# A cross-attention layer with adapters on eight cores: q and k stacks written by the compute engines, part of attention set beside the projections, one step list per engine

### What does this kernel compute?

```python
def _lora_linear(x, W, A, B):
    return x @ W + SCALING * (x @ A @ B)            # SCALING = 2, R = 16
# hidden_states [16, 112, 1024], traces [16, 375, 1024]; NH = 32, NKV = 8, HD = 32
q = _lora_linear(hidden_states, Wq, Aq, Bq)         # 32 heads
k = _lora_linear(traces, Wk, Ak, Bk)                # 8 heads, each shared by 4 query heads
v = _lora_linear(traces, Wv, Av, Bv)
scores = einsum('bhqd,bhtd->bhqt', q, k) / sqrt(HD)
attn = softmax(scores, axis=-1)
context = einsum('bhqt,bhtd->bhqd', attn, v)
out = hidden_states + _lora_linear(context, Wo, Ao, Bo)
```

### Which lines change?

The transfers that filled q_stack and k_stack are gone, and so are the staging tiles. ScalarE writes the high part of four heads' rows straight from PSUM into the stack (32 partitions, two banks at once), VectorE writes the low part, and GpSimd copies the high part to its second place. GpSimd also writes the rows of ones. The q projection is split: its first half of heads comes at the start, then k, and the second half and v are interleaved with the score matmuls and maxima of the first units. The units go (half 0, batch 0), (half 0, batch 1), (half 1, batch 0), (half 1, batch 1). A maximum is taken per head (64 reductions of 375 columns) and not per pair of heads (32 of 750), with three banks in turn. The reciprocals go in 8 pieces of 224 columns, not in 16 of 112. Only the last unit adds its third probability tile in the denominator matmuls; the other three units do it on GpSimd. All x subtractions and eight of the sixteen context subtractions are VectorE's. The output adapter's first product takes both batch elements in one matmul. The order of each engine is written out in a list of its own. The memory layout and the shapes of a few inputs follow.

```diff
-UNITS = [(0, 0), (1, 0), (0, 1), (1, 1)]
+SLOTS = 5
+UNITS = [(0, 0), (0, 1), (1, 0), (1, 1)]
...
+HEADS = JH * RH
+DIRECT = (3,)
+INV_PARTS = 2
 ADDS = [[[(0, 512)], [(512, 1024)]], [[(0, 512)], [(512, 768), (768, 1024)]]]
-VT = NB * TC
-VP = VT // 2
-assert TR * TC == NT and P == JH * HD and ROWS == 2 * NQ and TOK % 2 == 0
-
-
-Q_BANK = 0
-K_BANKS = (6, 4, 5, 7)
-XA_BANK = 4
-FOLD_BANKS = (5, 7, 5, 7, 5, 7, 5, 7)
-V_BANKS = (3, 4, 5)
-NAT_BANKS = ((0, 1), (2, 3))
-M_BANK = NAT_BANKS[1][0]
-S_BANKS = (7, 6)
+WO_POOL = (0, 1, 2, 3)
+CTX_POOL = (1, 3, 5, 7, 9, 11, 13, 15)
...
+PE_ORDER = """
+q*8 fold*2 q*16 xa q fold q*7 fold*2 k xab k*9 fold k*9 fold k*11 fold nat k*2 v*12 nat q*3 nat q nat q*2 nat
+q*3 nat q nat q nat q*4 nat q nat q nat q nat q nat q nat q nat q*2 nat q*6 turn q*3 xab nat*2 v*4 nat score*2
+nat*2 v*10 nat score nat*2 v*2 nat score nat score nat v nat score nat v nat score*2 nat v*2 nat*2 v*2 turn v
+nat*2 score v nat*2 v score nat v nat score v nat v score v*2 nat*3 v score*2 nat*2 v*4 score v nat*2 score nat
+den score*3 nat score turn nat score nat pv score nat*2 pv nat*3 score*2 pv nat*3 score*2 nat score*2 nat*2
+score den score*2 o nat score o*2 nat score pv score turn pv score o score pv o score*2 o score o score den
+score*2 oa score*2 o score*2 pv*2 score*2 pv*3 den o*8 pv o*8 oa o*2 oend o oend o*4 oend o oend
+"""
...
+ACT_ORDER = """
+wqh xh wqh kvab xh wqh*3 xh wqh xh qab xh wqh xh*2 wqh xh ch wqh ch*2 kvh*2 xah ch*3 kvh ch qh kvh qh*2 ch*4 qh
+ch kvh ch*4 kvh kh*3 kvh wqh kh*5 wqh*3 kvh neg mx qh*2 vo qh*2 woh exp*2 woh exp*6 woh neg mx vo woh exp*7 vo
+exp*4 neg exp mx woh exp*7 ath exp*3 vo exp*2 oab exp neg exp mx exp woh exp ath exp*12 woh*2 ath*2 toh
+"""
...
+DVE_ORDER = """
+wql*2 xl*2 wql kvabl xl wql*3 xl*2 wql xl qabl xl*2 wql*2 kva cl kva cl kvl*2 kva xal kva cl*2 kva kvl*2 ql*3 cl
+ql kva kvl cl*2 kva cl kvl kl*3 wql kva kvl kl*5 wql max*2 wql max*11 wql max*3 kvl max*2 ql max ql*3 max*29
+inv*2 max*8 norm max*6 atl inv*2 max*2 norm oabl atl inv*2 wol norm atl wol*3 inv*2 norm atl tol add*5
+"""
...
+POOL_ORDER = """
+one kvabd qabd cl*2 qd cl*4 kd cl*2 qd kd*3 one qd kd*4 qd*5 wol*2 sum1*2 wol sum1*2 sum2*4 wol sum1*4 sum2*4
+sum1*4 sum2*4 oabd sum1*4
+"""
...
+SP_ORDER = """
+x kvab wq x wq*2 x*2 wq qab x c0 wq x*2 wq c0*2 x wq wkv*4 c0*5 wkv*2 c1*4 wkv*2 wq*4 wo*8 oab res out*5
+"""
...
-            def stack_queries(j):
-                for n, src, split in ((0, qs_hi, q_hi_set), (2, qs_hi, q_hi_set), (1, qs_lo, q_lo_set)):
-                    sp.wait_ge(split, 2 * HALVES)
-                    sp.dma_start(qst[n * HD:(n + 1) * HD, j:NKV:JH, :, :, :].bitcast(F32)
-                                 .rearrange("p h r b q -> p h (r b q)"),
-                                 src[j * HD:(j + 1) * HD, :, :, :].bitcast(F32).rearrange("p h r n -> p h (r n)")
-                                 ).then_inc(q_in[j], 16)
-
-            def stack_keys(b, j):
-                c0, c1 = K_COLS[b]
-                sp.wait_ge(k_lo_set, HALVES * (b + 1))
-                for n, src in enumerate((ks_hi, ks_hi, ks_lo)):
-                    sp.dma_start(kst[n * HD:(n + 1) * HD, j:NKV:JH, c0:c1].bitcast(F32),
-                                 src[j * HD:(j + 1) * HD, :, c0:c1].bitcast(F32)).then_inc(k_in[b][j], 16)
...
+                if kind == "one":
+                    if n:
+                        pool.wait_ge(qab_hi, 3)
+                        pool.wait_ge(qab_lo, 2)
+                    pool.memset(kst[n][STK:STM, :, :].bitcast(F32), 1.0).then_inc(ones_row, 1)
...
+                elif kind == "qd":
+                    h, j = n // JH, n % JH
+                    pool.wait_ge(q_hi_set, n + 1)
+                    pool.tensor_copy(qst[h][2 * HD:STK, j, :, :, :].rearrange("p r b q -> p (r b q)"),
+                                     qst[h][0:HD, j, :, :, :].rearrange("p r b q -> p (r b q)")).then_inc(q_dup_set, 1)
+                elif kind == "kd":
+                    b, j = n // JH, n % JH
+                    pool.wait_ge(k_hi_set, n + 1)
+                    pool.tensor_copy(kst[b][HD:2 * HD, j:NKV:JH, :], kst[b][0:HD, j:NKV:JH, :]).then_inc(k_dup_set, 1)
...
+                elif kind == "qh":
+                    h, j = n // JH, n % JH
+                    act.wait_ge(q_done, h + 1)
+                    act.activation(qst[h][0:HD, j, :, :, :].rearrange("p (m r) b q -> p m (r b q)", m=2),
+                                   ps[j * HD:(j + 1) * HD, Q_BANK:Q_BANK + 2, 0:2 * ROWS], ACT.Copy).then_inc(q_hi_set, 1)
+                elif kind == "kh":
+                    b, j = n // JH, n % JH
+                    act.wait_ge(k_done, b + 1)
+                    if b and j == 0:
+                        act.wait_ge(qab_lo, 2)
+                    act.activation(kst[b][0:HD, j:NKV:JH, :], ps[j * HD:(j + 1) * HD, K_BANKS[b]:K_BANKS[b] + 2, 0:NTE],
+                                   ACT.Copy).then_inc(k_hi_set, 1)
...
+                elif kind == "ql":
+                    h, j = n // JH, n % JH
+                    part = lambda row: qst[h][row * HD:(row + 1) * HD, j, :, :, :].rearrange("p (m r) b q -> p m (r b q)", m=2)
+                    dve.wait_ge(q_hi_set, n + 1)
+                    dve.tensor_tensor(part(1), ps[j * HD:(j + 1) * HD, Q_BANK:Q_BANK + 2, 0:2 * ROWS], part(0), ALU.subtract
+                                      ).then_inc(q_lo_set, 1)
+                elif kind == "kl":
+                    b, j = n // JH, n % JH
+                    dve.wait_ge(k_hi_set, n + 1)
+                    dve.tensor_tensor(kst[b][2 * HD:STK, j:NKV:JH, :],
+                                      ps[j * HD:(j + 1) * HD, K_BANKS[b]:K_BANKS[b] + 2, 0:NTE],
+                                      kst[b][0:HD, j:NKV:JH, :], ALU.subtract).then_inc(k_lo_set, 1)
...
+                elif kind == "max":
+                    u, i = n // HEADS, n % HEADS
+                    w = (HEADS + 1) * u + i
                     dve.wait_ge(nat_done, n + 1)
-                    if i == 0 and u >= 2:
+                    if u >= 2:
                         dve.wait_ge(m_turned, u - 1)
-                    bank = NAT_BANKS[n % 2][0]
-                    dve.tensor_reduce(maxima[:, u % 2, 2 * i:2 * i + 2], ps[0:NQ, bank:bank + 2, off:off + NT], AX.X,
-                                      ALU.max).then_inc(max_done, 1)
+                    dve.tensor_reduce(maxima[:, u % 2, i:i + 1], ps[0:NQ, N_BANKS[w % 3], 0:NT], AX.X, ALU.max
...
+            def natural(n):
+                u, i = n // HEADS, n % HEADS
+                h, b = UNITS[u]
+                j, r = i // RH, i % RH
+                if r == 0:
+                    pe.wait_ge(q_lo_set, h * JH + j + 1)
+                    pe.wait_ge(q_dup_set, h * JH + j + 1)
+                    pe.wait_ge(k_lo_set, b * JH + j + 1)
+                    pe.wait_ge(k_dup_set, b * JH + j + 1)
+                pe.matmul(ps[0:NQ, n_bank(u, i), 0:NTE], qst[h][0:STK, j, r, b, :], kst[b][0:STK, h * JH + j, :],
+                          start=True, stop=True).then_inc(nat_done, 1)
```

More of the change, by code:

```diff
@@ L37 @@
 ROWS = NB * NQ
-TOK = NB * NT
 TC = 3
@@ L127, in attention_order @@
[L127 to L166, removed]
@@ L169 @@
-ORDER = attention_order()
+WO_POOL = (0, 1, 2, 3)
+CTX_POOL = (1, 3, 5, 7, 9, 11, 13, 15)
+assert TR * TC == NT and P == JH * HD and ROWS == 2 * NQ
+F_BANKS = (0, 1)
+N_BANKS = (2, 3, 4)
+S_BANKS = (5, 6)
+P_BANK = 7
+XA_BANK = N_BANKS[0]
+FOLD_BANKS = (N_BANKS[1], N_BANKS[2], N_BANKS[1], N_BANKS[2]) + (P_BANK,) * KP
+Q_BANK = F_BANKS[0]
+K_BANKS = (S_BANKS[0], F_BANKS[0])
+V_VISITS = [(0, (0, 1), P_BANK), (0, (2,), P_BANK), (1, (0, 1), F_BANKS[0]), (1, (2,), F_BANKS[1])]
+LAST_PV_BANK = S_BANKS[0]
@@ new lines, with steps @@
+"""
[6 more added lines that the diff above has]
+"""
+def steps(order):
+    seen, out = {}, []
+    for word in order.split():
+        kind, _, count = word.partition("*")
+        for _ in range(int(count or 1)):
+            out.append((kind, seen.setdefault(kind, 0)))
+            seen[kind] += 1
+    return out
@@ L172, in build_program @@
+PE_STEPS = steps(PE_ORDER)
+ACT_STEPS = steps(ACT_ORDER)
+DVE_STEPS = steps(DVE_ORDER)
+POOL_STEPS = steps(POOL_ORDER)
+SP_STEPS = steps(SP_ORDER)
 def build_program():
@@ new lines, in build_program @@
+        assert a2 <= at
+        r_w = at
+        wq_hi, at = place("wq_hi", [P, KC, HW], F32R, r_w)
+        r_wl = at
+        wq_raw, at = place("wq_raw", [P, KC, HW], F32, r_wl)
+        wq_lo, _ = place("wq_lo", [P, KC, HW], F32R, r_wl)
+        ct_hi, ct_raw, ct_lo, r_c = [], [], [], []
+        for b in range(NB):
+            r_c.append(at)
+            tile, at = place(f"ctx_hi{b}", [P, KC, NTE], F32R, at)
+            ct_hi.append(tile)
+            ct_raw.append(place(f"ctx_raw{b}", [P, KC, NTE], F32, at)[0])
+            tile, at = place(f"ctx_lo{b}", [P, KC, NTE], F32R, at)
+            ct_lo.append(tile)
@@ new lines, in build_program @@
+        r_wkv = []
```

(119 more changed lines are left out.)

955 lines of the change are left out of this document (384 added, 571 removed).

### Where does the old version spend its time?

How to read it: one execution, slowest core, us unless ns; L and a number is a source line. 1 busy time by engine, 2 the same in 40 slices (tenths; PEclk the granted TensorE clock), 3 DMA queues, 4 the chain that set the end, 5 groups by cost and what they waited for, 6 DMA issues and landing times.

```text
span 149.8 us, 3057 instructions; the slowest of 8 cores (145.7 to 149.8 us)
## 1 busy us (share of the span) xinstructions
PE 138.5 (92%) x868; PEld 109.9 (73%) x868; DVE 90.8 (61%) x115; ACT 75.7 (51%) x141; POOL 68.1 (45%) x62
## 2 busy tenths in 40 slices
PE   4989999995999999949999999989999999999991
PEld 4889999984999999949998854523567365547870
DVE  0265646549993005664797779886799954757012
ACT  3376569956938120200855787642778574401000
POOL 3042411595544970000003868899669996700000
PEclk9999888999998889996899999977999999999999
DMA  2889999999729987970265929998000000022012
GB/s 77 236 263 267 284 345 287 334 287 285 230 54 196 195 167 182 190 155 15 49 144 122 279 35 266 279 296 215 7 0 4 0 0 0 0 66 61 0 59 64
DMA packets 13630, 22.46 MB, mean 150 GB/s; under 512 B 1816, under 2 KB 9208, under 8 KB 13616
## 3 DMA queue, kind: packets, MB, share of 16 engines
q1 hardware_dynamic: 13328, 22.02, 55.8%
q10 hardware_dynamic: 288, 0.26, 0.5%
HBM read 16.24 MB, written 0.92 MB: 115 GB/s over the span
## 4 chain that ended last, share of the span: by engine, by line
PE 64%; SPq 11%; DVE 6%; DMA 6%; issue 5%; POOL 4%; ACT 1%; DVEq 0%; ACTq 0%
PE ps L512 12%; PE ps L514 12%; PE ps L513 12%; PE ps L608 7%; PE ps L661 7%; PE ps L648 6%; SPq L419 6%; SPq L410 4%; POOL prob_sum L504 4%; DMA wq_raw<-wq 3%; PE ps L680 3%; DMA k_stack<-k_stage_lo 3%; DVE wkv_lo L882 2%; DVE wkv_raw L877 2%; DVE q_stage_lo L911 1%
## 5 line engine op out<-in xcount | busy, mean ns | idle before, releaser
L951 DVE TENSOR_REDUCE maxima<-ps 112x2 f32<-112x750 f32 x32 | 29.3, 937 | 21.1 <-PE ps L608 20.8
L498 POOL TENSOR_TENSOR prob_sum<-probs 125x448 f32<-125x448 f32 x16 | 20.4, 1295 | 28.9 <-ACT probs L854 27.4
L854 ACT ACTIVATE probs<-ps 125x448 f32<-125x448 f32 x48 | 25.0, 542 | 14.1 <-PE ps L648 13.8
L608 PE MATMUL ps<-k_stack,q_stack 96*112 96x376 f32 x64 | 17.8, 360 | 2.8 <-DMA k_stack<-k_stage_lo 1.9
L480 POOL TENSOR_TENSOR ctx_lo<-ctx_raw,ctx_hi 128x376 fp32r<-128x376 f32 (+1 forms) x16 | 16.0, 1032 | 8.5 <-ACT ctx_hi L779 8.3
L512 PE MATMUL ps<-x_hi,wq_hi 128*128 128x224 f32 x64 | 18.7, 292 | 0.5 <-DVE wq_lo L905 0.5
L513 PE MATMUL ps<-x_lo,wq_hi 128*128 128x224 f32 x64 | 18.6, 291 | 0.0
L514 PE MATMUL ps<-x_hi,wq_lo 128*128 128x224 f32 x64 | 18.6, 291 | 0.0
L648 PE MATMUL ps<-q_stack,k_stack 97*125 97x448 f32 x48 | 17.8, 394 | 0.6 <-ACT probs L854 0.5
L905 DVE TENSOR_TENSOR wq_lo<-wq_raw,wq_hi 128x512 fp32r<-128x512 f32 (+1 forms) x17 | 11.6, 685 | 8.6 <-ACT wq_hi L769 8.4
L958 DVE RECIPROCAL inverse<-ps 128x112 f32<-128x112 f32 x16 | 12.1, 814 | 6.9 <-PE ps L680 6.9
(11 more groups left out here) (87 smaller groups left out, 289.9 us busy)
## 6 DMA issues: line engine op xcount, KB each, us to landing
wo_raw<-wo SPq DMA_DIRECT2D x8, 512.0 KB, 7.4
wq_raw<-wq SPq DMA_DIRECT2D x15, 256.0 KB, 7.9
wkv_raw<-wkv SPq DMA_DIRECT2D x8, 256.0 KB, 8.9
q_stack<-q_stage_hi SPq DMA_DIRECT2D x8, 224.0 KB, 3.4
ctx_raw<-ctx_t SPq DMA_DIRECT2D x8, 188.0 KB, 8.8
ctx_raw<-ctx_t SPq DMA_DIRECT2D x8, 187.0 KB, 8.7
x_raw<-x_t SPq DMA_DIRECT2D x8, 112.0 KB, 7.4
q_stack<-q_stage_lo SPq DMA_DIRECT2D x4, 224.0 KB, 3.8
```

The costliest lines, as they stand in the source:

```text
L498: pool.tensor_tensor(prob_sum[:, j, :], probs[:, first % SLOTS, j, :], probs[:, (first + 1) % SLOTS, j, :], ALU.add).then_inc(sum_half, 1)
L608: mm = pe.matmul(ps[0:NQ, NAT_BANKS[n % 2][e], 0:NTE], qst[0:STK, h * JH + j, r, b, :], kst[0:STK, h * JH + j, cols], start=True, stop=True)
L854: act.activation(probs[:, n % SLOTS, j, :], ps[0:TR, S_BANKS[(NS * u + i) % 2], 0:QH], ACT.Exp, scale=SM).then_inc(exp_done, 1)
L951: dve.tensor_reduce(maxima[:, u % 2, 2 * i:2 * i + 2], ps[0:NQ, bank:bank + 2, off:off + NT], AX.X, ALU.max).then_inc(max_done, 1)
```

### How fast was the old version?

| what | value |
|---|---|
| median of 3 runs | 151.21 us (151.04 to 151.26) |
| span of the profiled execution, slowest core | 149.8 us (cores 145.7 to 149.8) |
| TensorE (PE) busy | 138.5 us, 92% |
| VectorE (DVE) busy | 90.8 us, 61% |
| ScalarE (ACT) busy | 75.7 us, 51% |
| GpSimd (POOL) busy | 68.1 us, 45% |
| bytes moved by transfers | 22.46 MB |
| chain that ended last | PE 64%, SPq 11%, DVE 6%, DMA 6%, issue 5%, POOL 4% |

### What was expected?

VectorE's work, grown to about 117 us, was taken to bound the kernel up to the last maximum: 111 us there, plus 14 to the last denominators, plus 20.5 to the end, gave 145.5 us, range 139 to 154.

### What happened to the run time?

New time over old: 1.037, so slower.

The kernel after took 157.72 us (median of 4 runs, 156.42 to 157.97) against 151.24 us for the kernel before on the same chip (median of 4 runs, one more than above). The ratio is 1.037, with a 95% interval of 1.028 to 1.046: slower, by about 5.6 us. A time is the median of all executions, while a ratio leaves out those in which the cores of a die were slowed by a lower granted clock, so the two can differ a little. The time lies outside the forecast range, on the other side of no change.

A forecast was written before the change was run, and what follows sets the result against it.

The forecast's parts named there:

- Step 1: Attention waits for stack transfers until 66.9 us; TensorE, few matmuls in the 83 us after, takes half of q and all v.
- Step 2: VectorE's work over the whole kernel: 91 us become about 117, about 21 us of that after the last maximum.
- The 64 maxima: VectorE's maxima per head: 0.59 us each against 32 of 937 ns, +8 us.
- the longer reciprocals: VectorE's reciprocals: half as many, -2 us.
- The stack rows: VectorE's added subtractions: eight for q of 896 columns, +6 us, and eight for k of 752, +5 us.
- Step 3: Last maximum: VectorE starts at 7 us, so not before 103; with 8 us idle at hand-overs, 111 us.
- Step 4: After the last maximum: turned maximum, its transfer, twelve exponentials of 542 ns and the last sums, 14 us.
- Step 5: From the last denominators to the end: 18.6 us before, 20.5 with 24 output steps left.
- Step 6: First 50 us: VectorE, ScalarE nearly full too, runs behind TensorE's fixed order; 10 us more idle, 155 us; slower 0.29.

### Why was the prediction wrong?

The main cause of the measured loss: VectorE took over the stack rows and the subtractions before the first maximum, 44.1 us of work in the first 54.1 us where it had 28.4 in the first 57.0, and so the first maximum came only 2.9 us earlier although 70 matmuls fewer stood before it. With 11.8 us of VectorE's work in that first stage left out (the low parts of k, half of the context remainders) the kernel took 153.5 us and not 157.7, a ratio of 1.012 in place of 1.037, and all later stages kept their length. With VectorE's maxima halved as well it took 153.3 us against 153.2 for the kernel before. So about 3.8 of the 5.6 us hang on VectorE's work before the first maximum, and even with VectorE relieved twice nothing was won.

The stages show the same when TensorE's own work is taken off. An estimate of that work is the number of matmuls of each shape times the distance at which they start at full clock in these traces (0.111 us for 224 columns, 0.118 for 256, 0.172 for 376, 0.232 for 512, 0.206 for 448 columns of scores, 0.094 for the small ones of v and the denominators). It leaves unfilled, waits and slower clock together, 10.6 us before the first maximum in the kernel before and 14.0 in the kernel after, 8.3 and 11.4 us between the maxima, 7.3 and 8.0 us behind them: 3.4, 3.1 and 0.7 us more, with 1.6 us less work in all. With VectorE's 11.8 us left out the first stage has 10.8 us unfilled, as before. The output matmuls that moved behind the last denominators are therefore work moved and hardly a loss.

**Step 1: attention started late and TensorE had room behind the start.** The prediction read 54 matmuls in 10 us, and 83 us with "few matmuls for their length", as idle time that half of q and all of v could fill. This was the wrong step behind the direction. A matmul of 512 columns starts 0.232 us after the last, one of 224 columns 0.111 us: counts don't compare. Multiplied with such spacings, the matmuls of those 83 us make about 68 us. TensorE's matmuls filled about 81% of the stretch between the maxima before and 80% of it after (36 of 44.5 and 47 of 58.1 us, an estimate from the counts and spacings of both traces): the interleaving put 86 matmuls more into the stretch, and it got 13.6 us longer over the cores. With the second half of q and all of v set ahead of the first maximum again the kernel took 191.3 us, but there TensorE also stood still for 7.7 us and ran at half clock for 27 us between the maxima, so that run doesn't price the filling. The Trainium skill, in Perfetto Trace Analysis, Identifying the Most-Contended Engine, calls the busy share of matmuls no good measure of how near TensorE is to its limit; the trace agrees: between the maxima of the kernel before TensorE reads busy for 43.3 of 46.4 us, 93%, where the estimate gives 36 us of matmuls.

**Step 2: VectorE pays, 91 us become 117.** Direction right, size 6 us too large: 110.9 us were measured. The 64 maxima cost 0.542 us each and not 0.59; by busy time they came to 32.1 us against 29.3, which is 3 us more and not 8, as the slope of 0.93 ns a column, taken from subtractions, had been stretched over a reduction. The low parts of wo, which the prediction left alone, took 5.0 us and not 8.1. Against that, the longer reciprocals saved 0.2 us (12.1 to 11.9) and not 2. The stack rows came nearly as forecast, 8.7 us for q and 7.5 for k: 1.09 us for 896 columns on 32 partitions, where 448 columns on 128 partitions had taken 0.62. These operations on a quarter of the partitions cost nearly as much per column as those on all. The Trainium skill describes VectorE's hardware per lane, one of 128 partitions (VectorE: DVE Perf Modes, First, the fixed hardware budget); the trace agrees, with those two numbers.

**Step 3: the last maximum at 111 us.** It ended at 113.8 us on the profiled core, at 111.8 over the cores. But the reason given, that VectorE's list sets it all the way, held for the first stage only. Between the maxima 11.4 us less for VectorE shortened the stretch by 1.4 us (56.7 and not 58.1). With 7.1 us less for TensorE right behind the first maximum it took 60.0 us, at a halved clock for 6.8 us or more, and with both at once the kernel took 156.5 us. The near number came partly by luck.

**Step 4: 14 us from there to the last denominators.** 17.4 us were measured. The twelve exponentials of the last unit were counted at 542 ns each, 6.5 us. They started from 119.3 to 128.9 us, 9.6 us, since their score matmuls stand in TensorE's list between the weighting by v and output steps. The kernel before shows it too: there the twelve start from 118.3 to 128.7 us.

**Step 5: 20.5 us for the end.** 24.8 us were measured, and this was the term most mis-sized, by 4.3 us of the 12.2 that the forecast missed. The 18.8 us of before hold 16 output steps; 24 were left after. Eight steps of three matmuls at 0.232 us are 5.6 us, and the prediction added 1.9. To put those eight steps ahead of the last denominators cost 4.6 us more (162.3 us): the stage before had no room in the order tried, and in the last stage they had covered the wait for the last unit.

**Step 6: the way to the other side.** It was named as VectorE running behind the fixed order in the first 50 us, with 10 us more idle time and 155 us. The place was right. The idle time was not: VectorE was busy for 9.94, 9.76 and 9.75 of 10 us from 20 to 50 us, its list was full and TensorE was held back by it, and the last maximum came only 2.8 us behind the forecast. So a time near 155 is no proof of that path: the forecast missed 2.8 us up to the last maximum, 3.4 us to the last denominators and 4.3 us behind them. The sum also mixed two measures: its terms are from the profiled execution, whose span is 156.0 us where the runs give 157.7; that is the other 1.7 of the 12.2 us.

What stays open is what sets the 58 us from the first to the last maximum, above all the 40 us behind the second half of q. VectorE waits there for TensorE more than the other way: on a core with the full clock between the maxima, VectorE waited 6.6 us for score matmuls from 71 to 110 us, and TensorE 1.0 us for VectorE. That points to TensorE's fixed list, most of v's matmuls in it, but no run took a matmul out of those 40 us. Not tried either were GpSimd's sums (39.9 us of work there, 19.4 before) and the chain from unit to unit by scores, exponentials and sums. Each unit's first exponential followed the one before it by 13 to 17 us in every profile read here with the new order, with less VectorE work or with fewer matmuls.

### What carries over to other kernels?

Before work is moved beside a stage, weigh the stage in matmuls times their spacing, not by counts or busy share; here it was as full before as after. Moving transfers onto an engine was paid by the column and not by the byte: VectorE, writing 32 partitions at a time, took about 3.5 times as long per byte here as on 128 (1.09 us for 896 columns, 0.62 for 448), and that landed where its list was fullest. And compare what is left behind the last dependent step in both kernels: eight output steps more made the last stage 6 us longer here, and moving them forward helps only if the stage before has room.

### What did the runs show of the hardware?

- Work taken from TensorE can come back as clock. With 64 of 96 query matmuls left out around and after the first maximum, the granted clock went to half, 1.2 GHz, on all eight cores within 4 us of it, for 6.8 us or more (0.50 from 53.2 to 59.2 us on core 5), where in the kernel after it was full in that stretch. The Trainium skill tells in TensorE: Matmul & The Clock Gate, What's actually happening, that the clock depends on how busy the matmul array has lately been; this trace agrees.
- A halved clock of 6.8 us between the maxima went with a longer stretch: in the kernel after it was 56.9, 56.9 and 57.7 us long on the three cores without any and 59.5 to 59.7 us on the three with 6.8 us of it. This is a comparison of cores, and the halved clock can be what a longer wait left behind as well as its cause.
- At the start, after 2.7 us without a matmul, the spacing of matmuls of 224 columns was 0.214 us in place of 0.111, from 11.2 to 16.6 us on core 4. Two cores kept the full clock there, and their first maximum came no earlier (53.7 and 53.5 us, 52.9 to 54.1 on the others), so this wasn't the loss.
- A maximum over 187 columns took 0.352 us and one over 375 took 0.548, which is 1.04 ns a column.
